# Two heads on the two 64-row halves of the array, and a causal mask added by matmuls in a fused attention and feed-forward kernel

### What is the reference?

```python
tokens = jnp.concatenate([jnp.broadcast_to(P, (Bb, NPERSIST, D)), mem_tok, x], axis=1)
q, k, v = jnp.split(tokens @ Wqkv_attn.T, 3, axis=-1)      # then split into 16 heads of width 16
scores = jnp.einsum('bhnd,bhmd->bhnm', q, k) / jnp.sqrt(jnp.float32(dh))
causal = jnp.tril(jnp.ones((N, N), bool))
scores = jnp.where(causal, scores, jnp.float32(-1000000000.0))
attn = jax.nn.softmax(scores, axis=-1)
o = jnp.einsum('bhnm,bhmd->bhnd', attn, v)
y = o @ Wo.T
y = jax.nn.gelu(y @ ffW1.T + ffb1) @ ffW2.T + ffb2
out = y[:, NPERSIST + Tt:, :]
newQ = (out @ Wqkv.T)[..., :D]
x = _layernorm(x + out * _mem_read(newQ, pf))              # then a gated feed-forward block and a second layernorm
```

### What does the change do?

Each stack is arranged by head: a pair's first head has rows 0 to 63 and its second rows 64 to 127, with 48 rows for the three products, two for the maximum, and the rest unused. So a maximum matmul contracts 48 rows and a score matmul 50, and two successive ones of a pair use different halves of the rows. The maximum chunks are ordered so that the two heads of a pair follow each other, and places are cut so that a pair stays together. In the chunk on the diagonal two more bfloat16 matmuls, over 64 rows each, add the causal mask to its last 128 columns in PSUM (a shifted identity times a half of the mask); VectorE then takes a plain maximum everywhere, also where it used its operation that adds a mask and takes the maximum. A first chunk that was widened to 256 keys is read only from the first real key on.

```diff
+HEAD_ROWS = P // 2
+MAX_K = 3 * DH
+SCORE_K = MAX_K + 2
+K_PARTS, Q_PARTS = (0, 1, 0), (0, 0, 1)
...
-        for hl in range(GROUP):
+        for pair in range(GROUP // 2):
             at = end - sum(sizes)
             for s, w in enumerate(sizes):
-                out.append((hl, qt, s, at, w, s == len(sizes) - 1))
+                out += [(2 * pair + e, qt, s, at, w, s == len(sizes) - 1) for e in range(2)]
                 at += w
...
-TURN_LAG = 3
+TURN_LAG = 4
...
+def pair_cut(e):
+
+    entry = MAX_CYCLE[e]
+    return bool(entry and entry[2] is not None and entry[2] % 2)
...
     start = len(MAX_CYCLE) + TURN_LAG + 1 - done
+    start -= pair_cut(start)
     order = [(0, e) for e in range(start, len(MAX_CYCLE))] + [(1, e) for e in range(start)]
     n = len(order)
-    return start, [order[n * i // places:n * (i + 1) // places] for i in range(places)]
+    cuts = [n * i // places for i in range(places + 1)]
+    cuts = [c - (0 < c < n and pair_cut(order[c][1])) for c in cuts]
+    return start, [order[a:b] for a, b in zip(cuts, cuts[1:])]
...
-        masked = sb("masked", [P, TILE], BF16)
+
+        pick = sb("pick", [P, 2, P], BF16)
+        late = sb("late", [P, 2, P], BF16)
...
-            k_units = [t.rearrange("b (g q r) n -> (b g) r q n", g=HEADS // GROUP, q=GROUP // 2) for t in k_dram]
-            q_units = [t.rearrange("b (g h e r) n -> (b g) e r h n", g=HEADS // GROUP, h=GROUP // 2, e=2) for t in q_dram]
+            k_units, q_units = ([t.rearrange("b (g h e r) n -> (b g) e r h n", g=HEADS // GROUP, h=GROUP // 2, e=2) for t in ts]
+                                for ts in (k_dram, q_dram))
...
-                for n, part in enumerate((0, 1, 0)):
-                    sp.dma_start(k_stack[par][32 * n:32 * n + 32, :, :].bitcast(F32),
-                                 at(k_units[part]).rearrange("o r q n -> (o r) q n")).then_inc(unit_loaded[par], 16)
-                for n, part in enumerate((0, 0, 1)):
+                for stack, units, parts_of in ((k_stack, k_units, K_PARTS), (q_stack, q_units, Q_PARTS)):
                     for e in range(2):
-                        first = 32 * n + DH * e
-                        dst = q_stack[par][first:first + DH, :, :].rearrange("p (h e) n -> p e h n", e=2)[:, e]
-                        sp.dma_start(dst.bitcast(F32), at(q_units[part])[:, e].rearrange("o r h n -> (o r) h n")).then_inc(unit_loaded[par], 16)
+                        for n, part in enumerate(parts_of):
+                            first = HEAD_ROWS * e + DH * n
+                            sp.dma_start(stack[par][first:first + DH, 0:GROUP // 2, :].bitcast(F32),
+                                         at(units[part])[:, e].rearrange("o r h n -> (o r) h n")).then_inc(unit_loaded[par], 16)
                 sp.dma_start(v_aug[par][:, :, :], at(v_units).rearrange("o p t n -> (o p) t n")).then_inc(unit_loaded[par], 16)
...
-                    sp.dma_start(q_stack[par][96:98, hl, ti * TILE:(ti + 1) * TILE].bitcast(F32),
+                    first = HEAD_ROWS * (hl % 2) + MAX_K
+                    sp.dma_start(q_stack[par][first:first + 2, hl // 2, ti * TILE:(ti + 1) * TILE].bitcast(F32),
                                  neg_row[2 * hl:2 * hl + 2, :].bitcast(F32)).then_inc(neg_stored[ti], 16)
...
-            for n in range(2):
-                nc.gpsimd.memset(q_stack[n][:, :, :].bitcast(F32), 0.0).then_inc(stacks_cleared, 1)
             for ti in range(HALVES):
                 nc.gpsimd.memset(cmax[ti][:, :, :, :], -3e38).then_inc(stacks_cleared, 1)
 
-            pool.wait_ge(stacks_cleared, 4)
             for n in range(2):
-                nc.gpsimd.memset(k_stack[n][96:128, :, :].bitcast(F32), 1.0).then_inc(stacks_cleared, 1)
+                for e in range(2):
+                    first = HEAD_ROWS * e + HEAD_ROWS // 2
+                    pool.wait_ge(stacks_cleared, HALVES + 2 * n + e)
+                    nc.gpsimd.memset(k_stack[n][first:first + HEAD_ROWS // 2, :, :].bitcast(F32), 1.0).then_inc(stacks_cleared, 1)
...
-                hl, qt, _, first, w, _ = MAX_CHUNKS[ti][m]
+                hl, qt, _, first, w, diagonal = MAX_CHUNKS[ti][m]
                 q0 = ti * TILE + qt * P
-                nc.tensor.matmul(chunk_ps[(ti, m)][:, 0:w], q_stack[par][0:96, hl, q0:q0 + P], k_stack[par][0:96, hl // 2, first:first + w],
-                                 start=True, stop=True).then_inc(max_ready, 1)
+                rows = slice(HEAD_ROWS * (hl % 2), HEAD_ROWS * (hl % 2) + MAX_K)
+                mm = nc.tensor.matmul(chunk_ps[(ti, m)][:, 0:w], q_stack[par][rows, hl // 2, q0:q0 + P], k_stack[par][rows, hl // 2, first:first + w],
+                                      start=True, stop=not diagonal)
+                if diagonal:
+                    rows = slice(HEAD_ROWS * (hl % 2), HEAD_ROWS * (hl % 2 + 1))
+                    for h in range(2):
+                        mm = nc.tensor.matmul(chunk_ps[(ti, m)][:, w - P:w], pick[rows, h, :], late[rows, h, :], start=False, stop=h == 1)
+                mm.then_inc(max_ready, 1)
...
                 for e in range(PAIR):
-                    hl = PAIR * pair + e
+                    rows = slice(HEAD_ROWS * e, HEAD_ROWS * e + SCORE_K)
                     dst = sc_ps[n % 2][:, e, :]
                     q0 = ti * TILE
-                    mm = nc.tensor.matmul(dst[:, at:TILE], k_stack[par][:, hl // 2, k * P:(k + 1) * P],
-                                          q_stack[par][:, hl, q0 + at:q0 + TILE], start=True, stop=True)
+                    mm = nc.tensor.matmul(dst[:, at:TILE], k_stack[par][rows, pair, k * P:(k + 1) * P],
+                                          q_stack[par][rows, pair, q0 + at:q0 + TILE], start=True, stop=True)
                 mm.then_inc(score_ready, 1)
...
+            pe.wait_ge(mask_made, 8)
...
+            for e in range(2):
+                for h in range(2):
+                    rows, half = slice(HEAD_ROWS * e, HEAD_ROWS * (e + 1)), slice(HEAD_ROWS * h, HEAD_ROWS * (h + 1))
+                    nc.vector.tensor_copy(pick[rows, h, :], ident[half, :]).then_inc(mask_made, 1)
+                    nc.vector.tensor_copy(late[rows, h, :], mask_qk[half, TILE - P:TILE]).then_inc(mask_made, 1)
...
-                for m, (hl, qt, slot, _, w, diagonal) in enumerate(MAX_CHUNKS[ti]):
+                for m, (hl, qt, slot, at, w, _) in enumerate(MAX_CHUNKS[ti]):
                     n = len(MAX_CHUNKS[0]) * ti + m
                     dve.wait_ge(max_ready, MAX_UNIT * u + n + 1)
-                    dst, chunk = cmax[ti][:, qt, hl, slot:slot + 1], chunk_ps[(ti, m)][:, 0:w]
-                    if diagonal:
-
-                        dve.sem_inc(diagonal_seen, 1)
-                        nc.vector.tensor_tensor_reduce(out=masked[:, 0:w], in0=chunk, in1=mask_qk[:, TILE - w:TILE], scale=1.0, scalar=-3e38,
-                                                       op0=ALU.add, op1=ALU.max, accum_out=dst).then_inc(max_taken, 1)
-                    else:
-                        nc.vector.tensor_reduce(dst, chunk, AX.X, ALU.max).then_inc(max_taken, 1)
+
+                    dst, chunk = cmax[ti][:, qt, hl, slot:slot + 1], chunk_ps[(ti, m)][:, max(0, FIRST_KEY - at):w]
+                    nc.vector.tensor_reduce(dst, chunk, AX.X, ALU.max).then_inc(max_taken, 1)
```

More of the change, by code:

```diff
@@ L471, in build @@
         neg_stored = [sem(f"neg_stored{ti}") for ti in range(HALVES)]
-        cleared, diagonal_seen, diagonal_ready = sem("cleared"), sem("diagonal_seen"), sem("diagonal_ready")
+        cleared, mask_made, diagonal_ready = sem("cleared"), sem("mask_made"), sem("diagonal_ready")
         score_ready, exp_done, pv_done = sem("score_ready"), sem("exp_done"), sem("pv_done")
@@ L495, in build @@
         N_KV = 2 * KD
-        N_UNIT = 3 + 6 + 1
+        N_UNIT = 2 * (len(K_PARTS) + len(Q_PARTS)) + 1
         N_PERS = 2 + HEADS // GROUP
```

### What does the profiler show before the change?

One profiled execution on the slowest core, in us unless ns is written; L12 is line 12 of the kernel. 1 busy time (PEld: TensorE's weight loads), 2 busy tenths in 40 slices (PEclk: granted clock), 3 DMA queues, 4 the chain that ended last, 5 costly groups with the idle time before them and its releaser, 6 DMA issues. The chain is left out here.

```text
span 2859.9 us, 47663 instructions
## 1 busy us (share of the span) xinstructions
PE 2726.6 (95%) x14606; PEld 1823.2 (64%) x14606; DVE 1779.7 (62%) x3522; ACT 1562.9 (55%) x2211; POOL 207.0 (7%) x302
## 2 busy tenths in 40 slices
PE   7989999999999999999999999999898999999998
PEld 4558855545555455554555555588887888888886
DVE  3555587868777687776877877467764333333332
ACT  3336516656666566565665666866664434444442
POOL 4220000000000000000000002100000000000000
PEclk9999969999999999999999999999999999999999
DMA  4558970221122211222022220211114000000000
GB/s 176 203 207 291 279 229 6 59 56 39 25 59 59 56 26 39 59 59 56 8 56 59 58 57 9 74 52 51 44 37 170 15 9 22 22 22 22 22 15 8
DMA packets 105705, 201.25 MB, mean 70 GB/s; under 512 B 11040, under 2 KB 57376, under 8 KB 97184
## 3 DMA queue, kind: packets, MB, share of 16 engines
q1 hardware_dynamic: 105504, 198.77, 23.8%
HBM read 114.32 MB, written 83.89 MB: 69 GB/s over the span
## 5 line engine op out<-in xcount | busy, mean ns | idle before, releaser
L1405 ACT ACTIVATE probs<-ps 128x1024 f32<-128x1024 f32 (+3 forms) x960 | 852.0, 936 | 494.8 <-PE ps L1059 492.0
L1744 DVE TENSOR_REDUCE cmax<-ps 128x1 f32<-128x512 f32 (+4 forms) x1408 | 768.3, 581 | 144.7 <-PE ps L1034 119.5
L1034 PE MATMUL ps<-k_stack,q_stack 96*128 96x512 f32 (+4 forms) x1920 | 699.9, 411 | 7.7 <-DVE cmax L1744 1.6
L1034 PEld LDWEIGHTS ps<-k_stack,q_stack 96*128 96x128 f32 x1920 | 356.3, 194 | 415.0 <-DVE cmax L1744 267.9
L1059 PE MATMUL ps<-q_stack,k_stack 128*128 128x512 f32 (+2 forms) x1920 | 578.9, 387 | 22.7 <-issue 20.2
L1076 PE MATMUL ps<-probs,v_aug 128*32 128x512 f32 (+3 forms) x3840 | 476.9, 569 | 0.7 <-POOL probs L837 0.6
L1741 DVE CUSTOM_DVE_ANT_0 masked<-ps,mask_qk 128x512 bf16<-128x512 f32 x512 | 353.1, 690 | 180.7 <-PE ps L1034 178.0
L1059 PEld LDWEIGHTS ps<-q_stack,k_stack 128*128 128x128 f32 x1920 | 351.2, 193 | 106.8 <-ACT probs L1405 35.4
L1216 PE MATMUL ps<-a_hi,ffw_rest 128*128 128x512 f32 x640 | 252.0, 394 | 0.3 <-PEq L1243 0.3
L1216 PE MATMUL ps<-a_lo,ffw_rest 128*128 128x512 f32 x640 | 249.1, 389 | 0.0
L1570 ACT ACTIVATE full<-ps,cols 128x512 f32<-128x512 f32 x128 | 88.0, 688 | 281.9 <-PE ps L1216 281.9
(11 more groups left out here) (224 smaller groups left out, 3105.2 us busy)
## 6 DMA issues: line engine op xcount, KB each, us to landing
k_stack<-k_hi SPq DMA_DIRECT2D x32, 544.0 KB, 8.3
v_aug<-v_aug SPq DMA_DIRECT2D x16, 1088.0 KB, 14.5
ffw_in<-ffw SPq DMA_DIRECT2D x8, 1408.0 KB, 8.7
ffw_hi<-ffw_hi_st SPq DMA_DIRECT2D x8, 1408.0 KB, 4.8
ffw_lo<-ffw_lo_st SPq DMA_DIRECT2D x8, 1408.0 KB, 5.7
k_stack<-k_lo SPq DMA_DIRECT2D x16, 544.0 KB, 7.3
v_aug<-vx_st SPq DMA_DIRECT2D x32, 256.0 KB, 3.4
v_aug<-vm_st SPq DMA_DIRECT2D x32, 256.0 KB, 3.8
```

What stands on the lines that cost most here:

```text
L1034: nc.tensor.matmul(chunk_ps[(ti, m)][:, 0:w], q_stack[par][0:96, hl, q0:q0 + P], k_stack[par][0:96, hl // 2, first:first + w], start=True, ...
L1405: nc.scalar.activation(probs[:, n % NP_SLOTS, :, first:TILE], sc_ps[n % 2][:, :, first:TILE], ACT.Exp, scale=SCALE).then_inc(exp_done, 1)
L1744: nc.vector.tensor_reduce(dst, chunk, AX.X, ALU.max).then_inc(max_taken, 1)
```

### What were the times without the change?

| | |
|---|---|
| time, median of 3 runs | 2867.45 us (2866.96 to 2867.69) |
| span of the profiled execution, which has no separate time | 2859.9 us |
| TensorE matmul (PE) busy | 2726.6 us, 95% |
| TensorE weight load (PEld) busy | 1823.2 us, 64% |
| VectorE (DVE) busy | 1779.7 us, 62% |
| ScalarE (ACT) busy | 1562.9 us, 55% |
| GpSimd (POOL) busy | 207.0 us, 7% |
| mean granted TensorE clock | 0.979 |

### What happened to the run time?

The kernel now needs 3.8% more time.

The changed kernel takes 2973.25 us (median; 2963.85 to 2990.48) against 2867.2 us: slower, with a ratio of 1.0377 (95% interval 1.0342 to 1.0412), or +106 us. The profiled execution took 2963.85 us over a span of 2962.1 us. The attention, from the first value group to the last, went from 1412 us (432.2 to 1844.6) to 1502 us (445.6 to 1947.8), which is +90 us, and it begins 13 us later, of which 8.1 us are a wait for the first unit's load. The layers behind it are as before. (The prediction's stage of 1423 us runs from the first maximum to the last one.)

What follows compares the result with a forecast made beforehand. TensorE paces attention; scores (300 us) and maxima (175) less masks (about 100) save some 350 us there, but VectorE then limits, with neither engine fully fed: about 160 us saved, so 2707 us, range 2620 to 2800.

Steps and rivals of the forecast that it cites:

- row halves overlap: Attention on TensorE: two heads on different 64-row halves overlap, as the value matmuls already share the array by columns.
- 300 us on the scores: Score matmuls on TensorE: 1.28 to about 0.65 us a block, over 480 blocks, saves 300 us.
- 175 us on the maxima: Maximum matmuls on TensorE: 1408 off the diagonal pair into 704, about 0.25 us less a pair, saving 175 us.
- about 100 for the masks: 1024 added mask matmuls on TensorE, at an estimated 0.1 us each, cost about 100 us.
- the sum of some 350: Attention: TensorE alone would save some 350 us, from scores and maxima against the mask matmuls.
- VectorE would become the limit: Attention: VectorE still needs about 1100 us and becomes the limit; neither engine fully fed, so about 160 us saved.
- halving: Paired matmuls on TensorE: scores shrink from 1.28 to about 0.65 us a block, 1408 maxima pair into 704.
- some 50 were forecast: VectorE's reductions in attention, 1121 us: shorter accumulator reads and cut-back widened chunks shed only some 50 us.
- the forecast's 100 to 175: 1024 mask matmuls on TensorE: about 100 us at an estimated 0.1 us each, 175 us at most.
- The warning figure: Attention on TensorE: row halves do not overlap, masks add 100 us, ending at 2970 us; chance of slower 0.09.

### Why was the prediction wrong?

**The main cause is the unit's load, which the prediction left out altogether.** It added up TensorE's and VectorE's instructions alone and had no term for a DMA. The change also cut each key load, three DMAs into 32 partitions, into six into 16, because each head now has its own rows. In the traces the key packets, of 8704 bytes each, then take 1.10 us on average in place of 0.65 (packets told apart by their order of start), and a load, from its first issue to the landing of its last piece, 24 to 26 us in place of 17 to 20. The same blocks, now shorter, bring TensorE to the next unit's first maximum 18.7 us after the load's first issue on average, and no longer 20.9. The old kernel had no slack to speak of in eight of 14 units and some 3 to 6 us in the others, with 1.4 us of waits in all; the changed one waits 92 us in attention, 6.6 us a unit on average. With the later loads left out of both kernels (the later units use the first two units' data again), the changed kernel's attention takes 1354 us and the old one's 1407. With them it takes 1502 and 1412: the loads cost 148 us in the one and 6 in the other, and that turns a gain of 53 us into a loss of 90. Making only the cut to 16 partitions in the old kernel's load cost 98 us (2963.24 us), and cutting it into as many DMAs of 32 partitions cost nothing (2860.84 us). Issuing the changed kernel's load ahead of eight output stores took it from 2973.25 to 2881.04 us. No run gave the changed kernel a load as fast as the old one. The Trainium skill, SBUF — State Buffer, section "Door 1: The DMA port swizzle", says that a transfer's rate depends on how many of 16 ports its partitions reach, and measures 104 GB/s for partitions 0 to 15 and 189 for 0 to 31, for 1 MiB. The traces agree: in the old kernel with its key load in six DMAs, key packets took 1.14 us with 16 partitions to a DMA and 0.61 with 32, and the DMAs of 272 KB landed after 10.4 and 5.6 us. That the ports are the reason no run here tests.

**The waits came with a slower clock, and the prediction had no clock in it.** In a gap of 6.24 us the granted clock fell to 0.50, and it stayed there for 27 us (936 to 964 us). From the first maximum matmul to the last value group, the changed kernel had 388 us at that level, the old one 96. If each matmul is charged with the time to the next one's start, idle time apart, the 148 us that the loads cost the changed kernel are 92 us of idle time and 56 us of matmuls that took longer. Among the blocks that ran wholly at full clock, from one value group's start to the next, one took 2.66 us on average (384 blocks, 1022 us) against 2.85 before (460 blocks, 1309 us), worth 480 x 0.19 = 91 us. The waits take 92 back, and since attention as a whole lost 90 us, about 90 us remain, which is the share of the lower clock and of whatever else the gaps disturb; half of the 292 us more at half clock would be 146 at most. Not all of it comes from the loads: without them the changed kernel still had 198 us at the lower level. Cutting the old kernel's load shows the same two parts: 63.5 us of waits in attention, 8 at its start, and 188 us at the lower level in place of 96, for 98 us in all. The length of the slow stretch was not set by the gap alone: behind its load waits (4.7 to 8.2 us each) the changed kernel had stretches of 6.8 to 27.3 us at the lower level, the old kernel with the cut load, with waits of up to 7.6 us, none over 6.8. What makes the difference was not tested. The Trainium skill, TensorE: Matmul & The Clock Gate, section "HAM oscillation — how this bites in real kernels", describes matmul phases that each start at the low clock because of a DMA wait in front of them; these traces agree (0.50 in the 20 us behind the wait).

**That the row halves overlap was right, but the gain was sized far too high.** Pairs of scores overlap: four score matmuls of 512 columns took 0.63 us, as long as two before. But the prediction put 300 us on the scores and 175 us on the maxima, less about 100 for the masks, cut the sum of some 350 down to 160 us because VectorE would become the limit, and so came to 2707 us. Without loads in either kernel the changed one is 48 us faster (2832.71 against 2880.75 us). Charged with the time to the next matmul's start, the scores gave 138 us (436 to 298) and the maxima 87, the masks took 85, and more idle time and slower values and turns took another 88, which leaves the 53 us of attention. Three steps fail there. First, the scores were priced by their busy time, 0.64 us for a pair, while the next matmul started 0.47 us after the pair's start; they held TensorE for 436 us in all, so that even a perfect overlap could have given 218 us and not 300. Second, halving assumes that both of a pair can start together, while TensorE waited 75.5 us for banks that VectorE still held, and on the diagonal the second head's maximum started 0.71 us after the first's; idle time grew by 64 us. Third, even without any load the changed kernel's clock was lower: 198 us at the lower level against 96, which takes back up to 51 us. What makes it fall there was not isolated; gaps at the turn of a unit and for banks are candidates. The Trainium skill, TensorEngine Tiling (Array Packing), section "Key Properties", says that different tiles work in parallel; the traces agree for scores, where four matmuls of 512 columns took 0.63 us and two took 0.64 before.

**VectorE did not become the steady limit.** Its reductions fell by 82 us (1121 to 1039 us; some 50 were forecast), but it was idle 457 us in front of its maxima, and it held TensorE up for 73 us of bank waits only.

**The mask matmuls were not the trouble.** They took 131 us of busy time, inside the forecast's 100 to 175. With VectorE's masking maximum in their place the changed kernel took 2997.78 us, so dropping them brings nothing as long as the load is late; their worth with the load in time was not measured.

**The warning figure was right by accident.** The way to a slower kernel that the prediction named, row halves that do not overlap, gave 2970 us, close to the 2973 measured. The halves do overlap, and the time comes from the load and the clock.

### What carries over to other kernels?

Before a faster inner loop is priced, look at every double-buffered load that it must hide, that is, every load that fills the next unit's buffers while this one is computed. The time from issue to first use shrinks with the loop, and a total of waits near zero does not say how much slack there is: here 1.4 us of waits stood for loads that landed with next to nothing to spare in half of the units. Where a new layout changes which partitions a DMA fills, it can change the load's time even at the same bytes. A gap on TensorE is to be priced with the slow-clock stretch behind it, and an overlap by the time from one matmul's start to the next one's, not by busy time. The cheapest cure tried here was to issue the load ahead of the output stores.

### What did the runs show of the hardware that was not expected?

- 272 KB of keys into 32 partitions landed after 5.6 us, into 16 partitions after 10.4 us, with the 16 DMA engines near fully busy in both cases (a share of 0.97 and more in windows of 5 us within a load). Packets of the same size for the values, which fill 128 partitions, took 0.45 us in both kernels.
- From within a gap of 6.24 us on TensorE on, the granted clock was 0.50 for 27 us, although TensorE was busy for 9.8 to 10 of each 10 us behind it. In the old kernel with the key load cut to 16 partitions, with gaps of up to 7.6 us, no stretch was over 6.8 us.
- The same load in six DMAs of 32 partitions was slightly better than in three: 2860.84 us against 2866.06 us, a difference of 0.2%.
